# Last attention: exponentials divided as rows by VectorE and GpSimd before they are turned, instead of inverse sums turned by TensorE and applied to the output

## What was changed

The exponentials are multiplied by their inverse sums while they are still rows: three of the 12 heads on VectorE, nine on GpSimd. Only then does TensorE turn them, a slot later than before. The 24 inverse products, VectorE's copy of them and its product with the output are dropped. The shift of all-zero rows is replaced by a zero in the inverse (still from the fold), so that the exponentials wait only for the maxima and the first fold. ScalarE takes the output's high half straight from PSUM, VectorE its low half, which was GpSimd's. The folds are split over two slots, and the projections are spread otherwise over the slots. `over` repeats an operand along an axis.

```diff
-LAYER3_PLAN = dict(ATTENTION_PLAN, halve=[1, 5, 9, 13], invert=[7, 11, 15, 19], oT=[10, 14, 18, 22],
-                   out=[14, 18, 22, 26], y=[15, 19, 23, 27], load=[15, 12, 16, 32])
+LAYER3_PLAN = dict(ATTENTION_PLAN, exp=[2, 6, 10, 14], exp_pieces=4, halve=[1, 5, 9, 13], halve_on=[3, 7, 11, 15],
+                   invert=[6, 10, 14, 18], scale=[6, 10, 14, 18], turn=[7, 11, 15, 19], pt=[7, 11, 15, 19],
+                   values=[9, 13, 17, 21], o=[10, 14, 18, 22], out=[14, 18, 22, 26], y=[15, 19, 23, 27],
+                   load=[15, 15, 9, 10])
...
             pe.wait_ge(scores_taken, min(e + 2, GRAPHS) if isinstance(q, int) else e + 2)
-            pe.wait_ge(exp_done, e + 1)
+            if masked:
+                pe.wait_ge(exp_done, e + 1)
             for k in range(2):
                 for i in (2 * k, 2 * k + 1):
+                    if not masked and i < 2:
+                        pe.wait_ge(scaled[i], e + 1)
                     for c in range(C):
                         last = nc.tensor.transpose(square[:, i, c, :], sc[g % 2][:, i, c, :], ph.ident[:])
                 last.then_inc(pt_turned[k], 1)
...
-            if not masked:
-                pe.wait_ge(rc_ready, e + 1)
-                wait_bank(pe, j, "inverse", g)
-                for c in range(C):
-                    for i in range(HPC):
-                        last = nc.tensor.matmul(BANK["inverse", g][HD * i:HD * (i + 1), c * P:(c + 1) * P],
-                                                over(rc[:, i, c], HD, 1), ph.ident[:], start=True, stop=True)
-                last.then_inc(inverse_turned, 1)
...
-                act.wait_ge(negmax_done if masked else shift_ready, G * q + g + 1)
+                act.wait_ge(negmax_done, G * q + g + 1)
+                if not masked:
+                    act.wait_ge(folded, FOLDS * (G * q + g) + 1)
             for i, c in heads_of_piece(p):
                 row_sum = {} if masked else dict(accum_out=sums[g % 2][:, i, c:c + 1])
                 last = nc.scalar.activation(sc[g % 2][:, i, c, :], sc[g % 2][:, i, c, :], ACT.Exp,
-                                            bias=shifts[g % 2][:, i, c:c + 1], **row_sum)
+                                            bias=nm[g % 2][:, i, c:c + 1], **row_sum)
...
+        def take_o_hi(q, g):
+            if not real(q):
+                return
+            e = G * q + g
+            act.wait_ge(pv_done, e + 1)
+            if due(e - 1):
+                act.wait_ge(y_made, e - 1)
+            nc.scalar.activation(oT_hi[g % 2][:], chunks(ps_o), ACT.Identity).then_inc(oT_hi_done, 1)
...
-        def shift_empty(q, g):
-
-            if not real(q):
-                return
-            e = G * q + g
-            dve.wait_ge(negmax_done, e + 1)
-            nc.vector.tensor_scalar(pad[:], nm[g % 2][:], 0.0, -200.0, ALU.is_equal, ALU.mult).then_inc(pad_step, 1)
-            dve.wait_ge(pad_step, 2 * e + 1)
-            dve.wait_ge(folded, FOLDS * (e + 1))
-            nc.vector.scalar_tensor_tensor(out=pad[:], in0=fold[:, :, :, 0], scalar=0.0, in1=pad[:], op0=ALU.is_equal,
-                                           op1=ALU.mult).then_inc(pad_step, 1)
-            dve.wait_ge(pad_step, 2 * e + 2)
-            if due(e - 1):
-                dve.wait_ge(exp_done, e - 1)
-            nc.vector.tensor_tensor(shifts[g % 2][:], pad[:], nm[g % 2][:], ALU.add).then_inc(shift_ready, 1)
...
+            dve.wait_ge(folded, FOLDS * (e + 1))
             if masked:
-                dve.wait_ge(folded, FOLDS * (e + 1))
                 nc.vector.reciprocal(rc[:], fold[:, :, :, 0]).then_inc(rc_ready, 1)
-            else:
-                dve.wait_ge(exp_done, e + 1)
-                nc.vector.tensor_scalar(rc[:], sums[g % 2][:], 1e-30, None, ALU.max).then_inc(sums_kept, 1)
-                dve.wait_ge(sums_kept, e + 1)
-                nc.vector.reciprocal(rc[:], rc[:]).then_inc(rc_ready, 1)
+                return
+            nc.vector.tensor_scalar(pad[:], nm[g % 2][:], 0.0, 1.0, ALU.is_equal, ALU.mult).then_inc(pad_step, 1)
+            dve.wait_ge(pad_step, 2 * e + 1)
+            nc.vector.scalar_tensor_tensor(out=pad[:], in0=totals[g % 2][:], scalar=0.0, in1=pad[:], op0=ALU.is_equal,
+                                           op1=ALU.mult).then_inc(pad_step, 1)
+            dve.wait_ge(exp_done, e + 1)
+            nc.vector.reciprocal(inv[:], sums[g % 2][:]).then_inc(inv_done, 1)
+            dve.wait_ge(pad_step, 2 * e + 2)
+            dve.wait_ge(inv_done, e + 1)
+            if due(e):
+                dve.wait_ge(scaled[1], e)
+            nc.vector.scalar_tensor_tensor(out=rc[:], in0=pad[:], scalar=0.0, in1=inv[:], op0=ALU.is_equal, op1=ALU.mult)\
+                .then_inc(rc_ready, 1)
+
+        def scale_probs(q, g):
+            if not real(q):
+                return
+            dve.wait_ge(rc_ready, G * q + g + 1)
+            probs = sc[g % 2][:, 0:1]
+            nc.vector.tensor_tensor(probs, probs, over(rc[:, 0:1], P, 3), ALU.mult).then_inc(scaled[0], 1)
...
-        def divide_turned(q, g):
-
+        def take_o_lo(q, g):
             if not real(q):
                 return
             e = G * q + g
-            dve.wait_ge(inverse_turned, e + 1)
-            nc.vector.tensor_copy(inv[:], BANK["inverse", g][:, 0:D]).then_inc(inverse_taken, 1)
-            dve.wait_ge(pv_done, e + 1)
-            dve.wait_ge(inverse_taken, e + 1)
+            dve.wait_ge(oT_hi_done, e + 1)
             if due(e - 1):
-                dve.wait_ge(oT_lo_done, e - 1)
-            nc.vector.tensor_tensor(oT[g % 2][:], chunks(ps_o), inv[:].rearrange("p (c n) -> p c n", c=C), ALU.mult)\
-                .then_inc(oT_ready, 1)
+                dve.wait_ge(y_made, e - 1)
+            nc.vector.tensor_tensor(oT_lo[g % 2][:], chunks(ps_o), oT_hi[g % 2][:].bitcast(F32), ALU.subtract)\
+                .then_inc(oT_lo_done, 1)
...
-                for back, g in due_in(n, PLAN["o"]):
-                    (take_turned if masked else divide_turned)(j - 1 - back, g)
+                if masked:
+                    for back, g in due_in(n, PLAN["o"]):
+                        take_turned(j - 1 - back, g)
                 for back, g in due_in(n, PLAN["max"]):
                     row_maxima(j - 1 - back, g)
                 if masked:
@@ -1009,12 +982,15 @@
                 else:
                     for back, g in due_in(n, PLAN["pt"]):
                         take_probs(j - 1 - back, g, 1)
-                    for back, g in due_in(n, PLAN["exp"]):
-                        shift_empty(j - 1 - back, g)
                     for back, g in due_in(n, PLAN["y"]):
                         take_y(j - 1 - back, g)
                 for back, g in due_in(n, PLAN["invert"]):
                     invert_sums(j - 1 - back, g)
+                if not masked:
+                    for back, g in due_in(n, PLAN["scale"]):
+                        scale_probs(j - 1 - back, g)
+                    for back, g in due_in(n, PLAN["o"]):
+                        take_o_lo(j - 1 - back, g)
...
-        def halve(q, g):
+        def halve(q, g, steps):
 
 
             if not real(q):
                 return
             e = G * q + g
-            pool.wait_ge(exp_done if masked else scores_taken, e + 1)
-            if due(e):
-                pool.wait_ge(rc_ready if masked else shift_ready, e)
-            n, wide = P // 2, sc[g % 2]
-            for k in range(FOLDS):
-                if k > 0:
+            for k in steps:
+                n, wide = P >> k + 1, sc[g % 2] if k == 0 else fold
+                out = fold[:, :, :, 0:n]
+                if k == 0:
+                    pool.wait_ge(exp_done if masked else scores_taken, e + 1)
+                if k == 0 and masked and due(e):
+                    pool.wait_ge(rc_ready, e)
+                if not masked and k == FOLDS - 1:
+                    out = totals[g % 2][:].unsqueeze(3)
+                    if due(e - 1):
+                        pool.wait_ge(rc_ready, e - 1)
+                if due(FOLDS * e + k):
                     pool.wait_ge(folded, FOLDS * e + k)
-                nc.gpsimd.tensor_tensor(fold[:, :, :, 0:n], wide[:, :, :, 0:n], wide[:, :, :, n:2 * n], ALU.add)\
-                    .then_inc(folded, 1)
-                n, wide = n // 2, fold
+                nc.gpsimd.tensor_tensor(out, wide[:, :, :, 0:n], wide[:, :, :, n:2 * n], ALU.add).then_inc(folded, 1)
+
+        def scale_probs(q, g):
+            if not real(q):
+                return
+            pool.wait_ge(rc_ready, G * q + g + 1)
+            probs = sc[g % 2][:, 1:HPC]
+            nc.gpsimd.tensor_tensor(probs, probs, over(rc[:, 1:HPC], P, 3), ALU.mult).then_inc(scaled[1], 1)
...
-        def take_oT_lo(q, g):
-            if not real(q):
-                return
-            pool.wait_ge(oT_hi_done, G * q + g + 1)
-            nc.gpsimd.tensor_tensor(oT_lo[:], oT[g % 2][:], oT_hi[:].bitcast(F32), ALU.subtract).then_inc(oT_lo_done, 1)
...
```

(72 more changed lines are left out.)

## The computation

```python
q = (x @ Wq.T).reshape(B, N, NUM_HEADS, HEAD)
k = (x @ Wk.T).reshape(B, N, NUM_HEADS, HEAD)
v = (x @ Wv.T + bv).reshape(B, N, NUM_HEADS, HEAD)
a = jnp.einsum('bnhd,bmhd->bhnm', q, k) * SCALE + encoding_bias[:, None, :, :]
pad_mask = jnp.all(a == 0, axis=-1)
a = jnp.where(pad_mask[..., None], -jnp.inf, a)
a = jax.nn.softmax(a, axis=-1)
a = jnp.nan_to_num(a)
o = jnp.einsum('bhnm,bmhd->bnhd', a, v).reshape(B, N, HIDDEN)
return o @ Wo.T + bo
```

## The kernel as it stood

| | |
|---|---|
| median of 3 runs | 2907.39 us |
| profiled execution | 2902.61 us |
| span in its profile | 2900.8 us |
| TensorE matmuls busy | 2639.1 us (91%) |
| VectorE busy | 2127.4 us (73%) |
| ScalarE busy | 1578.0 us (54%) |
| GpSimd busy | 1437.2 us (50%) |

### Its profile

One profiled execution on the slowest core, in us unless ns is written; L12 is line 12 of the kernel. 1 busy time (PEld: TensorE's weight loads), 2 busy tenths in 40 slices (PEclk: granted clock), 3 DMA queues, 4 the chain that ended last, 5 costly groups with the idle time before them and its releaser, 6 DMA issues. The chain is left out here.

```text
span 2900.8 us, 64723 instructions
## 1 busy us (share of the span) xinstructions
PE 2639.1 (91%) x20928; PEld 2297.9 (79%) x20928; DVE 2127.4 (73%) x4994; ACT 1578.0 (54%) x4413; POOL 1437.2 (50%) x1789
## 2 busy tenths in 40 slices
PE   7999999879999978999995999999589988988997
PEld 5888888768888867989984988888377777777776
DVE  5888878747888874777876788877667766777765
ACT  5888887745445442544443334343256666666665
POOL 2666666733434340545543245454445555555554
PEclk9999999979999988999996999999699999999998
DMA  2111111121121213233233111112200101010100
GB/s 93 52 51 51 51 51 51 54 90 52 64 76 51 82 45 106 73 108 106 75 126 116 36 56 65 61 52 70 92 18 27 52 27 52 26 52 27 52 16 34
DMA packets 147041, 176.95 MB, mean 61 GB/s; under 512 B 5824, under 2 KB 146880, under 8 KB 146880
## 3 DMA queue, kind: packets, MB, share of 16 engines
q1 hardware_dynamic: 146880, 174.74, 18.5%
HBM read 111.81 MB, written 62.91 MB: 60 GB/s over the span
## 5 line engine op out<-in xcount | busy, mean ns | idle before, releaser
L1045 POOL TENSOR_TENSOR l_fold<-l_fold 128x384 f32<-128x384 f32 (+5 forms) x768 | 358.1, 466 | 60.2
L475 PE MATMUL l_ps_proj<-w_hi,l_hT_hi 128*128 128x384 f32 x960 | 363.0, 378 | 23.5 <-DVE l_v L909 11.8
L1045 POOL TENSOR_TENSOR l_fold<-l_sc 128x768 f32<-128x768 f32 x128 | 235.2, 1838 | 279.3 <-DVE l_sc L877 166.9
L477 PE MATMUL l_ps_proj<-w_hi,l_hT_lo 128*128 128x384 f32 x960 | 323.5, 337 | 0.0
L476 PE MATMUL l_ps_proj<-w_lo,l_hT_hi 128*128 128x384 f32 x960 | 323.3, 337 | 0.0
L804 ACT ACTIVATE l_sc<-l_sc,l_shift 128x128 f32<-128x128 f32 x768 | 296.7, 391 | 13.0 <-DVE l_shift L899 13.0
L466 PE MATMUL l_ps_proj<-l_hT_hi,w_hi 128*128 128x512 f32 x576 | 248.3, 431 | 21.0 <-ACT l_qT L793 15.6
L704 PE MATMUL l_ps_r<-ident,l_sc 128*128 128x128 f32 x1536 | 198.6, 281 | 57.9 <-ACT l_sc L804 50.0
L704 PEld LDWEIGHTS l_ps_r<-ident,l_sc 128*128 128x128 f32 x1536 | 176.7, 144 | 80.3 <-issue 59.4
L804 ACT ACTIVATE l_sc<-l_sc,l_nm 128x128 f32<-128x128 f32 x768 | 239.0, 394 | 0.5 <-DVE l_nm L883 0.4
L468 PE MATMUL l_ps_proj<-l_hT_hi,w_lo 128*128 128x512 f32 x576 | 229.2, 398 | 0.0
(11 more groups left out here) (285 smaller groups left out, 7859.7 us busy)
## 6 DMA issues: line engine op xcount, KB each, us to landing
l_x<-mid SPq DMA_DIRECT2D x32, 768.0 KB, 4.6
mid<-l_x SPq DMA_DIRECT2D x30, 768.0 KB, 3.9
l_x<-in_x_dram SPq DMA_DIRECT2D x16, 768.0 KB, 4.7
l_adj<-in_adj_dram SPq DMA_DIRECT2D x48, 256.0 KB, 4.6
l1a_x<-mid SPq DMA_DIRECT2D x16, 768.0 KB, 6.8
l1b_x<-mid SPq DMA_DIRECT2D x16, 768.0 KB, 6.7
h_mid<-l1a_cs SPq DMA_DIRECT2D x15, 768.0 KB, 4.7
mid<-l1b_x SPq DMA_DIRECT2D x15, 768.0 KB, 7.8
```

The source lines that it names most:

```text
L475: mm(out, hi, self.w_hi[m][:, c, :], start=(c == 0), stop=False)
L477: return mm(out, lo, self.w_hi[m][:, c, :], start=False, stop=(c == C - 1))
L1045: nc.gpsimd.tensor_tensor(fold[:, :, :, 0:n], wide[:, :, :, 0:n], wide[:, :, :, n:2 * n], ALU.add)\
```

## On the chip

New time over old: 1.0113, so slower.

The kernel takes 2941.51 us (median of 4 runs, 2940.17 to 2942.58), beside 2908.29 us before, measured alongside (2906.47 to 2909.68). The ratio is 1.0113, 95% interval 1.01 to 1.0125: slower by 1.1%, where 2870 us and a range to 2918 us were forecast.

A forecast was written before the change was run, and what follows sets the result against it. The prediction took the loop through GpSimd's product, not TensorE, to bound the last attention: 10.5 us plus about 0.8, some 11.3 to 11.5 instead of 12.0 us a graph. That gains 32 to 45 us: 2870 us, range 2842 to 2918.

The forecast's parts named there:

- TensorE set the pace before: Last attention of the kernel before: TensorE, busy for 90% at the full granted clock, sets the 12.0 us a graph.
- its inverse products, 0.84 us a graph: TensorE, last attention: dropping 24 products a graph gives 64 x 0.84 = 54 us if its remaining waits stay.
- the loop through GpSimd's product: Last attention: scores to copy closes in each graph and sets the new pace, 11.3 to 11.5 us, rather than TensorE.
- its bare length: The loop's steps from scores to copy, with semaphores, before values and norm operations: 10.5 us a graph.
- 2.75 were forecast: GpSimd's product on nine heads: 1152 elements in about 2.75 us, from 1.83 us for 768 elements.
- the exponentials would not bind: Last attention: exponentials start earlier, not waiting for the full fold, and should not bind; no size given.
- taking values and the norm's small operations: Last attention: these fall into the loop in some graphs and add about 0.8 us in the mean (estimate).
- a graph took 12.0 us before: Last attention of the kernel before: 46 of each per-graph operation in 550 us, so 12.0 us a graph.
- the long form: Last attention: GpSimd still folding or VectorE late, loop 1.5 us longer, 12.8 us a graph, 2955 us; slower had 0.22.
- VectorE and GpSimd make their heads side by side: Product in the last attention: three heads on VectorE, nine on GpSimd; only GpSimd's 2.75 us was counted in the loop.
- TensorE's clock: Last attention: TensorE was taken as busy at the full granted clock; no term was given for a slower one.

## Looking back

### Why the prediction was wrong

The kernel became slower by 1.1% because the new product on GpSimd stands in a loop that every graph has to go through: scores, bias, maxima, inverses, product, turning, copy out of the four banks, next scores. With nearly all of GpSimd's product left out (9 of its 1152 elements of each partition made) the changed kernel took 2852.6 us instead of 2941.5, and 1.9% less than the kernel before. In the middle of the layer a graph took 12.8 us with the product, where it took 11.9 before.

- **That TensorE set the pace before, so that its inverse products, 0.84 us a graph, would give up to 54 us: wrong.** With 23 of the 24 left out of the kernel before, and nothing else changed, 26.5 us were gained, 0.41 us a graph. Two of the four graphs of a quad took 10.3 and 12.0 us with these products and without them; the other two lost 0.4 us each (12.7 to 12.3, 11.7 to 11.3). At 90% busy TensorE was still waiting for the exponentials before it turned them, and this wait grew when its work shrank, from 21.9 to 33.4 us in 600. More than half of the gain, some 18 us, is not the products' time at all: the profile of the kernel before has five pauses of 2.4 to 3.0 us ahead of the scores, and half the clock behind two of them, and without the products there are none. What makes these pauses stays open.
- **That the loop through GpSimd's product would set the pace: right, and so was its bare length.** Forecast 10.5 us; in the one graph of four in which nothing else falls into it, it took 10.6 us. The product took 2.48 us where 2.75 were forecast, and here two errors cancelled: taken from the fold's speed, 2.4 ns an element, it was priced too high (it made 1.67 ns), and the 0.56 us for which it stood behind VectorE's product were not in the price. That the exponentials would not bind was right: in the middle of the layer TensorE no longer waited for them.
- **That taking values and the norm's small operations add 0.8 us in the mean: this is the step that failed.** The four graphs of a quad took 13.0, 12.8, 10.6 and 13.4 to 15.0 us, some 2.1 us a graph over the bare loop in the middle of the layer. What was missed lies in the fixed order of the engines. VectorE, before it comes to the inverses, waits 1.31 us for ScalarE's half of the next quad's inputs and makes its own half, 0.56 us; with that half made behind the inverses the kernel was 27 us faster than the changed one. TensorE turns inputs ahead of the next scores and waits for VectorE's output rows for it, 0.75 us more in two graphs of four. In the fourth graph GpSimd has 4.1 us of norm, bias rows and fold ahead of its product.
- **That a graph took 12.0 us before: 11.8.** The figure came from a count of 46 graphs in 550 us of the middle of the layer, where it was 11.9; over all 63 intervals from scores to scores it was 11.82 us, since the first and last quads are shorter. That made the gain 11 us too large (63 x 0.18).
- **That the long form, about 12.8 us a graph because GpSimd is still folding or VectorE comes late, was the less likely way.** It was the way it went: 12.8 us in the middle of the layer, 12.51 over all of it. (2955 us were named for this way.) The loop was summed from mean durations, but the waits of engines for each other inside it were not followed through one quad.
- **That VectorE and GpSimd make their heads side by side** was taken for granted. They do not: with nine heads on GpSimd and three on VectorE, GpSimd's part took 2.48 us, with six and six 2.24 us, and with 9 elements 0.58 us, each time VectorE's own 0.56 or 0.96 us plus 1.67 ns for each of GpSimd's elements. With six and six the kernel took 2894 us, about 46 us less than as changed, since GpSimd's part was a little shorter, less was left to do behind it, and the clock stayed up in the middle of the layer.
- **TensorE's clock** had no place in the sum. Before the change the turning of a graph took 1.47 to 1.53 us in all but four of 64 graphs, and those four lie in the first and last quads. After it TensorE stood still twice for over a microsecond around three transposes in every fourth graph; in nine of the 13 in the middle of the layer the granted clock fell to 0.50 (1.2 GHz), and the nine transposes that follow took 1.8 to 2.2 us instead of 1.2. These nine graphs took 14.8 to 15.0 us, the other four 13.4 to 13.5: about 13 us in all.

What stays open in part is the fourth graph. From its maxima to its inverses it took 4.8 us, 2.2 more than the bare loop, and two small VectorE instructions were held there by GpSimd's work in all 14 such graphs, for 2.4 us together: the test of the maxima for zero until GpSimd's bias rows had ended, and the test of the sums for zero until its fold had ended. But GpSimd's product comes behind the same fold in its own queue and started only 0.5 us after it, so that without this blocking at most 0.5 us would be won in such a graph (estimate from the timeline). Moving the norm's step on GpSimd behind the product, meant to free 2.3 us there, left the kernel at 1.011 of the time before: the fold then ran against VectorE's moments, held one of 4 elements for 1.82 us, and ScalarE waited 2.94 us for the norm. No kernel was run in which the fourth graph has neither the queue nor the blocking. Nor was one run with VectorE's product left out, which would have shown GpSimd's product unhindered.

### What to carry to other kernels

Before work goes from the busiest engine to one with room, write down the loop that the new work closes (buffer reused, in which order of each engine) and follow it through a whole period of the schedule, with each engine's waits in it, one graph at a time; means over graphs hid 2 us of 12.5. What the busiest engine is spared is worth its full time only if it waits for nothing: leaving the work out of the old kernel measures this at once, here 26 us of 54, and a comparison of both graph by graph shows that only 0.8 us of 3.4 in a quad were the work's own. Two engines with room are not two engines side by side: of one product split over VectorE and GpSimd, with two operands in SBUF on both, the parts took the sum of their times.

### What the runs showed of the hardware

- A VectorE instruction with two inputs in SBUF and a GpSimd instruction did not overlap in these runs; whichever came first kept the other for its whole length. VectorE's test of the sums for zero, on 12 elements, took 0.17 us mostly and 1.77 us behind a fold of 1.85 us on GpSimd; one of its moments, 4 elements, 1.82 us behind a fold of 1.84; GpSimd's product cut down to 9 elements 0.58 us behind VectorE's of 0.56. The Trainium skill says this in SBUF — State Buffer, Summary: rules for kernel authors: where a VectorE instruction has two inputs in SBUF and the GpSimd one reads SBUF, the second to issue fully blocks until the first is finished. The trace agrees in all three cases.
- One input is not always enough to be free of it: VectorE's test of the maxima for zero, 12 elements and one input in SBUF, took 0.78 to 0.95 us in all 14 graphs into which the norm falls, where it took 0.16 to 0.35 in the others, and ended 0.03 us after GpSimd's addition of the bias rows. VectorE's maxima (one input, 1.75 us), its copy out of PSUM (0.96 us) and the output's low half (one of two operands in PSUM, 0.56 us) kept their lengths beside GpSimd's work in every graph.
- GpSimd's product with a repeated operand took 1.67 ns an element once VectorE's product is taken off (1.93 us for 1152 elements, 1.29 us for 768); the plain addition of the fold took 1845 / 768 = 2.40 ns, its start included.
- TensorE, at full clock and then with only 0.58 us of matmuls in 3 us, was granted 0.50 for the next 3 us, and 0.99 over the 6 us after that. This came in nine of 13 graphs with the same waits; in the other four it did not, as in one with 0.56 us of matmuls in 3 us, granted 1.00 over them and the next 3 us.
